# Waits for a PSUM bank carried out only in steps that hold the piece of work they guard

**Trace summary.** How to read it: one execution, slowest core, us unless ns; L and a number is a source line. 1 busy time by engine, 2 the same in 40 slices (tenths; PEclk the granted TensorE clock), 3 DMA queues, 4 the chain that set the end, 5 groups by cost and what they waited for, 6 DMA issues and landing times.

```text
span 781.7 us, 19444 instructions
## 1 busy us (share of the span) xinstructions
PE 693.2 (89%) x6408; PEld 445.2 (57%) x6408; DVE 531.1 (68%) x1849; ACT 591.8 (76%) x1690; POOL 552.7 (71%) x464
## 2 busy tenths in 40 slices
PE   4567798989898989999999999998989898989765
PEld 1225566656565656556556565565657565666533
DVE  3256586868777686867859769686777767686513
ACT  3245797887878787888978978878787878787841
POOL 3295988698968895777765758669986889595300
PEclk9987999999999999999999999999999999999987
DMA  7202030302020301111001020130202020100200
GB/s 199 67 0 56 1 83 1 87 2 57 0 56 1 83 2 28 29 32 43 1 15 42 0 42 15 31 98 2 56 1 56 1 56 1 42 2 6 51 14 28
DMA packets 16050, 27.15 MB, mean 35 GB/s; under 512 B 2312, under 2 KB 9936, under 8 KB 14928
## 3 DMA queue, kind: packets, MB, share of 16 engines
q1 hardware_dynamic: 15952, 25.90, 13.4%
HBM read 8.08 MB, written 1.05 MB: 12 GB/s over the span
## 4 chain that ended last, share of the span: by engine, by line
PE 60%; DVE 19%; issue 12%; POOL 4%; ACT 3%; DMA 0%; DVEq 0%; SPq 0%; POOLq 0%; ACTq 0%
DVE sc L1255 8%; PE psum L250 7%; PE psum L461 6%; PE psum L251 6%; PE psum L252 6%; PE psum L529 6%; PE psum L477 4%; PE psum L451 4%; PE psum L490 4%; PE psum L536 3%; DVE t_swap L1226 3%; PE psum L406 2%; DVE t_cos L1218 2%; POOL t_sin L1540 2%; DVE ha_hi L1308 2%
## 5 line engine op out<-in xcount | busy, mean ns | idle before, releaser
L1540 POOL TENSOR_TENSOR t_sin<-t_swap,rope_l 128x512 f32<-128x512 f32 x128 | 164.4, 1284 | 62.7 <-DVE t_swap L1226 61.6
L1013 ACT ACTIVATE pr<-sc,shift 128x128 f32<-128x128 f32 x512 | 198.3, 395 | 4.7 <-DVE shift L1255 3.4
L1565 POOL TENSOR_TENSOR pr<-pr,r_sum 128x512 f32<-128x512 f32 x128 | 133.5, 1044 | 78.5 <-DVE r_sum L1266 77.8
L1255 DVE CUSTOM_DVE_ANT_0 sc<-psum,mask,neg_rq 128x128 f32<-128x128 f32 x512 | 141.8, 346 | 47.5 <-PE psum L451 47.1
L1023 ACT ACTIVATE prT<-psum 128x512 f32<-128x512 f32 x128 | 74.2, 590 | 64.9 <-PE psum L461 64.2
L1218 DVE TENSOR_TENSOR t_cos<-psum,rope_l 128x512 f32<-128x512 f32 x128 | 86.8, 678 | 44.7 <-ACT sq L961 38.9
L461 PE MATMUL psum<-ident,pr 128*128 128x128 f32 x512 | 79.5, 290 | 31.5 <-DVE t_swap L1226 25.8
L461 PEld LDWEIGHTS psum<-ident,pr 128*128 128x128 f32 x512 | 64.2, 149 | 70.3 <-issue 36.6
L1013 ACT ACTIVATION_READ_ACCUMULATOR pr<-sc,shift 128x1 f32 x512 | 99.6, 195 | 0.0
L1226 DVE STREAM_SHUFFLE t_swap<-psum 128x512 f32<-128x512 f32 x128 | 93.8, 733 | 0.0
L1557 POOL TENSOR_TENSOR q_sb<-t_cos,t_sin 128x512 f32<-128x512 f32 x64 | 84.1, 1324 | 5.2 <-PE psum L451 2.7
(11 more groups left out here) (128 smaller groups left out, 1438.6 us busy)
## 6 DMA issues: line engine op xcount, KB each, us to landing
v_a<-v_b SPq DMA_DIRECT2D x16, 512.0 KB, 4.5
v_a<-v_b SPq DMA_DIRECT2D x16, 256.0 KB, 5.3
w_qk<-in_w_qk SPq DMA_DIRECT2D x4, 512.0 KB, 4.1
H<-XS SPq DMA_DIRECT2D x16, 128.0 KB, 4.0
H<-XS SPq DMA_DIRECT2D x16, 127.5 KB, 3.4
w<-in_w SPq DMA_DIRECT2D x4, 341.0 KB, 4.4
X<-in_x SPq DMA_DIRECT2D x4, 256.0 KB, 4.9
w_v<-in_w_v SPq DMA_DIRECT2D x4, 256.0 KB, 5.7
```

The lines of the kernel that those rows point to most:

```text
L1013: e = nc.scalar.activation(pr[:, m % 2, i, :], sc[:, m % 2, i, :], ACT.Exp, bias=shift[:, m % 2, i:i + 1], scale=-1.0, accum_out=p_sum[:, ...
L1255: op = nc.vector.tensor_tensor_reduce(sc[:, m % 2, i, :], psum[:, B_SCORE[m][h], p * 128:(p + 1) * 128], mask[:, m % 2, :], neg_rq[:, m, p ...
L1540: nc.gpsimd.tensor_tensor(seq_view(t_sin[:, c % 2, :]), seq_view(t_swap[:, c % 2, :]), rope_l[:, layer_of(g), t:t + 1, :].to_broadcast([12 ...
L1565: nc.gpsimd.tensor_tensor(p, p, r_sum[:, m % 2, heads].unsqueeze(2).to_broadcast([128, HALF, 128]), ALU.mult)\
```

**Old kernel.**

- median of 3 runs: 785.38 us (784.2 to 787.87)
- profiled execution, its own time: 783.57 us
- its span in the profile: 781.7 us
- PE (TensorE matmul) busy: 693.2 us, 89%
- ACT (ScalarE) busy: 591.8 us, 76%
- POOL (GpSimd) busy: 552.7 us, 71%
- DVE (VectorE) busy: 531.1 us, 68%
- mean granted TensorE clock: 0.967 of full speed
- chain that ended last: PE 60%, DVE 19%, issue 12%, POOL 4%, ACT 3%

**Computes.**

```python
x = x + 0.5 * ffn(layernorm(x))     # two layers of attention + gated MLP
x = x + attn(layernorm(x))          # state-space scan, then a SiLU MLP
x = x + 0.5 * ffn(layernorm(x))     # the same two layers, same weights

def ffn_layer(x):                   # 8 heads of 64, window 64
    q, k, v = split(shift_token(x) @ wqkv)
    q, k = rotary_xpos(l2norm(q) * qs, l2norm(k) * ksc)
    x = x + local_attention(q, k, v) @ wo
    h = layernorm(shift_token(x)) * lg + lb
    a, g = split(h @ w1 + b1)
    return x + (a * gelu(g)) @ w2 + b2

def attn(x):                        # "SSM" below
    u = rmsnorm(x) ; h_t = sigmoid(log_lambda) * h_(t-1) + u_t @ B.T
    x = x + h @ C.T + D_skip * u
    z = rmsnorm(x)
    return x + (silu(z @ w1.T) * (z @ w3.T)) @ w2.T
```

**Modification.** Each wait for a bank ahead of an SSM piece, a first-normalisation piece or a result piece gets a second condition: it is carried out only in steps in which that piece exists. Nothing else is changed: no piece of work, no order, no bank. The core of the diff (the same form is used at the other SSM pieces, `in_variance` and `in_turn`):

```diff
                 project(k - 4, 4)
-                if item(k - 4):
-                    pe.wait_ge(swap_done, 8 * (k - 4) + 3)
+                if of_unit(k - 11):
+                    if item(k - 4):
+                        pe.wait_ge(swap_done, 8 * (k - 4) + 3)
                 ssm_gate(k - 11, 0)
-                if item(k - 4):
-                    pe.wait_ge(v_copied, 4 * (k - 4) + 1)
+                if of_unit(k - 11):
+                    if item(k - 4):
+                        pe.wait_ge(v_copied, 4 * (k - 4) + 1)
                 ssm_value(k - 11, 0)
-                if item(k - 5):
-                    pe.wait_ge(o_copied, 4 * (k - 5) + 1)
+                if of_unit(k - 11):
+                    if item(k - 5):
+                        pe.wait_ge(o_copied, 4 * (k - 5) + 1)
                 ssm_gate(k - 11, 1)
-                if item(k - 4):
-                    pe.wait_ge(q_ln, k - 3)
+                if of_unit(k - 11):
+                    if item(k - 4):
+                        pe.wait_ge(q_ln, k - 3)
                 ssm_gate(k - 11, 2)
-                if item(k - 4):
-                    pe.wait_ge(swap_done, 8 * (k - 4) + 4)
+                if of_unit(k - 11):
+                    if item(k - 4):
+                        pe.wait_ge(swap_done, 8 * (k - 4) + 4)
                 ssm_value(k - 11, 1)
...
                 ssm_down(k - 11, 0)
-                if item(k - 6):
-                    pe.wait_ge(x_added, k - 5)
+                if of_unit(k - 11):
+                    if item(k - 6):
+                        pe.wait_ge(x_added, k - 5)
                 ssm_value(k - 11, 2)
                 ssm_down(k - 11, 1)
-                if item(k - 4):
-                    pe.wait_ge(q_ln, k - 3)
-                if of_unit(k - 2):
-                    pe.wait_ge(in_ready, k - 1)
-                if of_unit(k - 2):
-                    pe.wait_ge(in_sq, k - 1)
+                if of_unit(k - 1):
+                    if item(k - 4):
+                        pe.wait_ge(q_ln, k - 3)
+                    if of_unit(k - 2):
+                        pe.wait_ge(in_ready, k - 1)
+                    if of_unit(k - 2):
+                        pe.wait_ge(in_sq, k - 1)
                 in_center(k - 1)
...
-                if item(k - 6):
-                    pe.wait_ge(gelu_done, 3 * (k - 6) + 3)
-                if item(k - 5):
-                    pe.wait_ge(probs_copied, 8 * (k - 5) + 6)
-                if item(k - 4):
-                    pe.wait_ge(v_copied, 4 * (k - 4) + 2)
-                if of_unit(k - 20):
-                    pe.wait_ge(fin_copied, k - 19)
+                if of_unit(k - 19):
+                    if item(k - 6):
+                        pe.wait_ge(gelu_done, 3 * (k - 6) + 3)
+                    if item(k - 5):
+                        pe.wait_ge(probs_copied, 8 * (k - 5) + 6)
+                    if item(k - 4):
+                        pe.wait_ge(v_copied, 4 * (k - 4) + 2)
+                    if of_unit(k - 20):
+                        pe.wait_ge(fin_copied, k - 19)
                 turn_result(k - 19)
```

More of the change, by code:

```diff
@@ L636, in step @@
                 if of_unit(k - 11):
-                    pe.wait_ge(S["silu"], 3 * (k - 11) + 2)
+                    if of_unit(k - 11):
+                        pe.wait_ge(S["silu"], 3 * (k - 11) + 2)
                 ssm_down(k - 11, 0)
-                if item(k - 6):
-                    pe.wait_ge(x_added, k - 5)
+                if of_unit(k - 11):
+                    if item(k - 6):
+                        pe.wait_ge(x_added, k - 5)
                 ssm_value(k - 11, 2)
                 ssm_down(k - 11, 1)
-                if item(k - 4):
-                    pe.wait_ge(q_ln, k - 3)
-                if of_unit(k - 2):
-                    pe.wait_ge(in_ready, k - 1)
-                if of_unit(k - 2):
-                    pe.wait_ge(in_sq, k - 1)
+                if of_unit(k - 1):
[5 more added lines that the diff above has]
+                        pe.wait_ge(in_sq, k - 1)
                 in_center(k - 1)
@@ L672, in step @@
                 gate(k - 6, 0)
-                if item(k - 4):
-                    pe.wait_ge(swap_done, 8 * (k - 4) + 3)
-                if of_unit(k - 2):
-                    pe.wait_ge(in_ln, k - 1)
+                if of_unit(k - 1):
+                    if item(k - 4):
+                        pe.wait_ge(swap_done, 8 * (k - 4) + 3)
+                    if of_unit(k - 2):
+                        pe.wait_ge(in_ln, k - 1)
                 in_variance(k - 1)
@@ L718, in step @@
                 k_sum(k - 4)
-                if item(k - 6):
-                    pe.wait_ge(gated_done, 3 * (k - 6) + 3)
+                if of_unit(k - 11):
+                    if item(k - 6):
+                        pe.wait_ge(gated_done, 3 * (k - 6) + 3)
                 ssm_product(k - 11, "cent2", "x2", B_S_CENT2, center_w)
@@ L729, in step @@
                 turn_probs(k - 5, 2, 0)
-                if item(k - 6):
-                    pe.wait_ge(gated_done, 3 * (k - 6) + 2)
+                if of_unit(k - 11):
+                    if item(k - 6):
+                        pe.wait_ge(gated_done, 3 * (k - 6) + 2)
                 ssm_product(k - 11, "var2", "sq2", B_S_VAR2, mean_w, s_sq[:])
@@ L772, in step @@
                 spread_k(k - 4)
-                if item(k - 4):
-                    pe.wait_ge(rq_ready, k - 3)
+                if of_unit(k - 10):
+                    if item(k - 4):
+                        pe.wait_ge(rq_ready, k - 3)
                 ssm_product(k - 10, "cent", "x1", B_S_CENT, center_w)
@@ L780, in step @@
                 values_out(k - 5, 2)
-                if item(k - 4):
-                    pe.wait_ge(k_ready, 4 * (k - 4) + 2)
+                if of_unit(k - 10):
+                    if item(k - 4):
+                        pe.wait_ge(k_ready, 4 * (k - 4) + 2)
                 ssm_product(k - 10, "var", "sq", B_S_VAR, mean_w, s_sq[:])
@@ L815, in step @@
                 scores(k - 4, 0)
-                if of_unit(k - 1):
-                    pe.wait_ge(in_copied, k)
+                if of_unit(k):
+                    if of_unit(k - 1):
+                        pe.wait_ge(in_copied, k)
                 in_turn(k)
-                if item(k - 5):
-                    pe.wait_ge(probs_copied, 8 * (k - 5) + 7)
+                if of_unit(k - 10):
+                    if item(k - 5):
+                        pe.wait_ge(probs_copied, 8 * (k - 5) + 7)
                 ssm_product(k - 10, "yms", "ysq", B_S_YMS, mean_w, s_sq[:])
@@ L848, in step @@
                 project(k - 3, 1)
-                if item(k - 4):
-                    pe.wait_ge(v_copied, 4 * (k - 4) + 4)
+                if of_unit(k - 10):
+                    if item(k - 4):
+                        pe.wait_ge(v_copied, 4 * (k - 4) + 4)
                 ssm_states(k - 10)
@@ L856, in step @@
                 out_project(k - 5)
-                if item(k - 4):
-                    pe.wait_ge(shift_ready, 4 * (k - 4) + 2)
+                if of_unit(k - 10):
+                    if item(k - 4):
+                        pe.wait_ge(shift_ready, 4 * (k - 4) + 2)
                 ssm_read_out(k - 10)
@@ L891, in step @@
                 project(k - 3, 2)
-                if item(k - 4):
-                    pe.wait_ge(shift_ready, 4 * (k - 4) + 3)
+                if of_unit(k - 10):
+                    if item(k - 4):
+                        pe.wait_ge(shift_ready, 4 * (k - 4) + 3)
                 ssm_product(k - 10, "xms", "xsq", B_S_XMS, mean_w, s_sq[:])
```

**Forecast.** In stretches without SSM pieces, TensorE and VectorE were taken to alternate on the path that sets the end. 785.4 us less 16.0 us (moved wait) and 2 us (clock) gave 767.4 us; predicted 767 us, range 761 to 773.

**After the run.** Faster: a run takes 4.8% less time than it did.

The kernel after takes 748.12 us (median of 4, 747.66 to 749.05) against 785.55 us before (784.2 to 787.87): the ratio is 0.9522, 95% interval 0.9498 to 0.9547. The forecast was 767 us, range 761 to 773. The change made the kernel faster as said, by twice as much. The profiled execution has a span of 746.6 us (before 781.7), and the mean granted clock of TensorE is 0.985 (before 0.967).

The account below looks back on a forecast made before the run.

Parts of the forecast that it names:

- The place and the way: Steps without SSM piece k-11: transposes and projection 5 run during the fourth shuffle, the wait moves to projection 6; 16.0 us.
- That wait: Wait for VectorE's fourth shuffle ahead of the transposes of L461: 2.6 us idle, ten times; removing it gains 16.0 us.
- The sum: Whole kernel: 785.4 us less 16.0 us for the moved wait and 2 us for the clock, 767.4 us.
- The clock: Transposes to projection 6: lower clock behind the pause, 1.39 us more in other such steps; some goes, 2 us over five or so.
- Removed waits at other places had no idle time behind them: All changed waits other than the one for the fourth shuffle: claimed to give nothing.
- The way to the other side: Ahead of the scores: GpSimd's rotations and VectorE's key scaling return 1.6 us each step, added conflicts make 787 us; slower 0.015.

**Why the prediction had the direction and the place, and half of the size.**

The cause of the measured 37.4 us: in ten steps without the SSM pieces that the waits guard, TensorE no longer stops for 2.6 us ahead of the transposes of probabilities, which didn't need what it waited for. Two waits had to go together for that, the one for VectorE's fourth shuffle of the step and the one for `x_added`, an addition of VectorE's that ends 0.6 us behind it. With the shuffle's wait alone made conditional the kernel took 783.65 us against 785.94; with that and the wait for the scaled keys 772.75; with `x_added` as the third 758.62; with all of the change 748.12. (The wait for `x_added` alone was not made conditional in any run.) From the start of the shuffle to the start of projection 6, the first matmuls that do need it, the ten steps took 36.2 us in sum before and 7.8 us after: 28.4 us less, where the whole span shrank by 35.1 us. Of these 28.4 us, 16.0 us are work done during the wait, 8.2 us the lower clock behind the pause, and 4.2 us a later start behind the end of the wait, which is put down to wait instructions.

**The place and the way: right.** The prediction said that the transposes and projection 5 would run during the fourth shuffle, that the wait would move to projection 6, and that this brings 1.60 us ten times. After the change the transposes start 1.56 us ahead of the shuffle, projection 6 waits for the shuffle, and VectorE's run from the scores to the shuffle is 19.38 us as before. So what TensorE gained carried through to the next step.

**"That wait", in the singular: wrong.** The prediction put the gain on the wait for the fourth shuffle alone, and never looked at `x_added`, whose wait the diff removes between the two groups of four transposes. The trace of before could not show it as a wait: it had ended by the time TensorE came to it. The sum came out all the same, as the change removes both. Alone, the wait I named brings 2.3 us, since its idle time only moved to `x_added` (1.4 us, ten times) and to ScalarE's copy of the attention output (0.7 us), and in seven of the ten steps matmuls behind that ran at the lower clock. Put back alone in the kernel after, it costs 20.6 us. Waits that stand behind one another mask each other; neither number is "the price" of the wait.

**The start behind the wait: a term left out.** I took the idle time to shrink to about 1 us. It shrank to 0.60 us. Before, the transposes started 1.20 us behind the start of the shuffle; with the shuffle's wait put back into the kernel after, 0.78 us. In the first case the compiled program has three more wait instructions behind the one with the decisive wait (the one that ends last), in the second the decisive wait stands on the matmul itself. Six waits on semaphores long reached, added around that wait in the kernel after, put two wait instructions behind it and moved projection 6 from 0.78 to 1.04 us. So two cost 0.26 us and three 0.42 us. Ten times 0.42 us are 4.2 us. The Trainium skill's page "Perfetto Trace Analysis" (Identifying Dependency Chains) says that an instruction that waits on several engines may have wait instructions put in front of it; the compiled program agrees, and the price of 0.13 to 0.14 us for each that stands behind the decisive wait is this case's own.

**The clock: the right mechanism, mis-sized.** I gave it 2 us in all. TensorE's granted clock behind the pause, before, in a step whose eight transposes took 1.94 us and in one in which they took 1.07 (the stretch, its length, busy time of PE, PEld, DVE, ACT and POOL, the granted clock, the share of DMA, GB/s):

```profile
613.78:615.30 1.52, 1.52 (x7) 1.52 (x8) 1.36 (x4) 0.40 (x1) 1.44 (x2) 0.50 0.00 0
...
573.38:574.90 1.52, 1.52 (x11) 1.43 (x12) 1.36 (x4) 0.86 (x3) 1.44 (x2) 1.00 0.00 0
```

Behind 2.6 us of idle time the clock was granted at half, 1.2 in place of 2.4 GHz, in six of the ten steps, and cost 1.3 to 1.4 us in each up to projection 6: 8.2 us. In the full-clock steps TensorE ran into a wait of 0.45 us later on, for an input of the MLP's last product (`gated`), so the net difference between the two kinds of step was 0.8 to 1.0 us. Both went. After the change, behind pauses of 0.6 us, the clock stayed at 1.00, in the stretch below and from 76.5 to 724 us as a whole:

```profile
593.07:595.00 1.93, 1.93 (x8) 1.61 (x9) 1.79 (x4) 1.91 (x8) 1.83 (x2) 1.00 0.00 0
76.50:724.00 647.50, 624.66 (x6098) 404.54 (x6090) 491.38 (x1713) 551.57 (x1600) 509.57 (x422) 1.00 0.13 31
```

The Trainium skill's page "TensorE: Matmul & The Clock Gate" (What's actually happening) calls the lower clock the default, which activity releases; the rows agree in that the lower clock came behind the pause, and it did so in six steps of ten. I had one step of each kind in front of me, and counted five low ones, but gave them 0.4 us each although my own rows said 1.39.

**"Removed waits at other places had no idle time behind them": wrong.** Before, TensorE stood idle for 0.46 us ahead of a projection of the values (values_in 1) in eleven steps, and what ended it was VectorE's scaling of the keys. Waits of TensorE before: waiter, waited for: us in total, times, longest.

```profile
PE psum L250 <- DVE k_sb L1234: 6.9, 12, 1.8
PE psum L529 <- DVE gated L1319: 3.8, 6, 1.0
```

The first line is this one, the second the wait for `gated`. The wait for the scaled keys belonged to an SSM product of steps 10 to 13, and was on the list of the change. Made conditional alone it brings 5.3 us (780.63 against 785.94), most of it in the first steps with attention work, as the clock behind the long pause took back most of what the ten steps gained. In the kernel after, the stretch from the spreading of the keys' factors to that projection is 0.53 us shorter in each of the eleven (2.68 to 2.15 us), 5.8 us in sum. I had read only the longest line of the waits, and had not asked of the smaller ones whose waits they were.

**The way to the other side: there, but small.** I named GpSimd's rotations as what might take the gain back in each step. It does so in two of the ten steps, in which it also splits weights: 40.2 us in place of 37.5, 5.5 us in both. In the other eight TensorE does not wait for it.

**The ends of the kernel: left out.** The sum counted ten steps. Of the 35.1 us of span, 2.7 us were gained before the first of them, and 7.2 us from the last one's first piece (q_sum) on, of which 2.5 us are that step's own gain ahead of projection 6 and values_in 1. So 7.4 us lie outside what the sum looked at; which of the removed waits brings them wasn't taken apart.

**What to carry to other kernels.**

A wait in program order costs by where it stands, also when what it guards isn't there: condition it like the work it guards. Before you price a removed wait, list in order all waits between it and the next instruction, and the ends of what they wait for; the next one takes over, and a removed wait that shows no idle time may be the one that makes another removal pay. Then go through every line of idle time in the profile, small ones too, and ask whose wait it is: here one of 0.5 us stood in each of eleven steps.

**What the runs showed of the hardware.**

- Wait instructions whose semaphores have long been reached cost TensorE time when they stand behind the one that ends last: two of them 0.26 us, and the three of before the change 0.42 us. Both numbers are against a kernel in which that wait stands on the matmul itself. In front of an instruction that TensorE reaches while earlier matmuls still run, as the transposes at 590.73 us after the change, they don't show: one stands there in the compiled program, and TensorE has no idle time.
- The compiler's order of the waits is not that of the source. Ahead of the same transposes, the wait that ends last stood four instructions ahead of the matmul before the change, and on the matmul itself with that wait alone put back into the kernel after.
- Pauses of TensorE of nearly equal length (2.57 to 2.61 us) were followed by the low clock in six steps and by the full one in four. Behind pauses of 2.15 to 2.17 us it fell in seven steps of ten. Behind 0.6 us (after the change), and behind 0.73 us ahead of the transposes with three waits made conditional, it held in all ten. What tells the six from the four stays open.
